# Moving the spread of a reciprocal behind the transposes in a two-layer attention CIN kernel

**Trace summary.** How to read it: one execution, slowest core, us unless ns; L and a number is a source line. 1 busy time by engine, 2 the same in 40 slices (tenths; PEclk the granted TensorE clock), 3 DMA queues, 4 the chain that set the end, 5 groups by cost and what they waited for, 6 DMA issues and landing times.

```text
span 2537.0 us, 105619 instructions
## 1 busy us (share of the span) xinstructions
PE 2489.6 (98%) x35456; PEld 2040.0 (80%) x35456; DVE 2050.1 (81%) x2459; ACT 1788.9 (71%) x4223; POOL 2077.1 (82%) x1721
## 2 busy tenths in 40 slices
PE   5999999999999999999999999999999999999899
PEld 4788888888888888888888888888888888888599
DVE  7888888888888888888888888888888888888710
ACT  3777777777777777777777777777777777777522
POOL 3998989899898989889898989889898889888100
PEclk9999999999999999999999999999999999999999
DMA  4422222222222222222222222222222222223395
GB/s 149 122 60 62 54 66 54 62 60 59 61 58 64 52 63 59 60 60 60 62 54 66 54 60 60 61 61 58 62 54 66 54 62 60 59 61 100 70 232 106
DMA packets 420895, 178.20 MB, mean 70 GB/s; under 512 B 343152, under 2 KB 419952, under 8 KB 420080
## 3 DMA queue, kind: packets, MB, share of 16 engines
q1 hardware_dynamic: 420848, 177.55, 30.6%
HBM read 96.59 MB, written 80.77 MB: 70 GB/s over the span
## 4 chain that ended last, share of the span: by engine, by line
PE 96%; DVE 2%; SPq 1%; ACT 0%; DMA 0%; POOL 0%; issue 0%; DVEq 0%; POOLq 0%
PE psM L451 23%; PE psA L373 20%; PE psS L391 18%; PE psZ L422 13%; PE psB L405 6%; PE psZ L443 4%; PE psZ L427 3%; PE psM L443 3%; PE psM L477 2%; PE psA L477 1%; PE psS L462 1%; PE psA L492 1%; SPq L318 0%; DMA arg<-z_dram 0%; ACT E L612 0%
## 5 line engine op out<-in xcount | busy, mean ns | idle before, releaser
L612 ACT ACTIVATE E<-psA 128x400 f32<-128x400 f32 x2560 | 1173.2, 516 | 378.5 <-PE psA L373 378.1
L903 DVE TENSOR_TENSOR E<-E,psB 128x2000 f32<-128x2000 f32 x512 | 1119.4, 2228 | 105.7 <-PE psB L405 103.7
L451 PE MATMUL psM<-cw_sb,y0T 124*128 124x200 f32 (+1 forms) x3328 | 740.8, 343 | 0.0
L373 PE MATMUL psA<-q_st,a_diag 128*128 128x200 bf16 x5120 | 688.2, 253 | 6.1 <-ACT E L612 3.8
L373 PEld LDWEIGHTS psA<-q_st,a_diag 128*128 128x128 bf16 x5120 | 494.9, 120 | 151.7 <-issue 85.1
L451 PEld LDWEIGHTS psM<-cw_sb,y0T 124*128 124x128 f32 (+1 forms) x3328 | 532.3, 191 | 14.5
L391 PE MATMUL psS<-E,ones_f 128*32 128x200 f32 x10240 | 484.1, 334 | 0.8 <-ACT E L612 0.8
L772 POOL TENSOR_TENSOR arg<-arg,s 128x1600 f32<-128x1600 f32 x124 | 451.9, 3645 | 9.7
L770 POOL TENSOR_TENSOR arg<-arg,rec 128x1600 f32<-128x1600 f32 x124 | 357.4, 2882 | 69.8 <-DVE rec L849 69.8
L422 PE MATMUL psZ<-E,v_st 128*32 128x200 f32 x8192 | 393.6, 333 | 0.3 <-DVE E L903 0.3
L391 PEld LDWEIGHTS psS<-E,ones_f 128*32 128x32 f32 x10240 | 308.5, 110 | 100.9 <-ACT E L612 1.0
(11 more groups left out here) (58 smaller groups left out, 2477.7 us busy)
## 6 DMA issues: line engine op xcount, KB each, us to landing
q_st<-q_parts SPq DMA_DIRECT2D x256, 200.0 KB, 3.6
a_diag<-a_parts SPq DMA_DIRECT2D x2048, 3.8 KB
q_parts<-q_out SPq DMA_DIRECT2D x128, 250.0 KB, 2.0
E<-z_dram SPq DMA_DIRECT2D x64, 250.0 KB, 9.4
q_parts<-q_out SPq DMA_DIRECT2D x128, 100.0 KB, 2.0
z_dram<-zS SPq DMA_DIRECT2D x512, 25.0 KB, 1.5
out<-ks SPq DMA_DIRECT2D x512, 0.8 KB
z_dram<-zS SPq DMA_DIRECT2D x512, 12.5 KB, 1.4
```

The costliest lines, as they stand in the source:

```text
L373: mm = nc.tensor.matmul(psA[:, bank, j * G:(j + 1) * G], a_diag[:, s, u, :, fa], q_st[:, s, u, :], start=True, stop=True)
L451: mm = nc.tensor.matmul(psM[:, 0:J], y0T[0:n, c, :], cw0_sb[0:n, c, :], start=i == 0, stop=i == NCH0 - 1)
L612: nc.scalar.activation(E[:, e, c // 2, (c % 2) * 2 * G:(c % 2 + 1) * 2 * G], psA[:, ARG_BANK[c], 0:2 * G], ACT.Exp).then_inc(exp_done, 1)
L903: v.tensor_tensor(x, x, psB[:, :, p * G:(p + 1) * G].unsqueeze(1).to_broadcast((P, FA, 2, G)), ALU.mult).then_inc(norm_done, 1)
```

**Old kernel.**

| | before |
|---|---|
| median of 3 runs | 2539.87 us |
| profiled execution, own time | 2538.8 us |
| its span | 2537.0 us |
| granted TensorE clock | 0.998 |
| TensorE matmul busy | 2489.6 us (98%) |
| GpSimd busy | 2077.1 us (82%) |
| VectorE busy | 2050.1 us (81%) |
| ScalarE busy | 1788.9 us (71%) |
| TensorE share of the chain that ended last | 96% |

**Computes.**

```python
def _cin(inputs, params):            # inputs (512, 40, 32)
    res, outs = inputs, []
    for wq, wk, wv, cw in params:    # cw (1, 40*40, 200), then (1, 40*200, 200)
        x0_wk = inputs * wk
        x0_wv = inputs * wv
        xi_wq = res * wq
        phi = einsum('bfk,bgk->bkfg', x0_wk, xi_wq)
        alpha = softmax(phi, axis=2)
        x = alpha * transpose(x0_wv, (0, 2, 1))[:, :, :, None]
        out = einsum('bkc,cj->bjk', x.reshape(B, K, -1), cw[0])
        outs.append(out)
        res = out
    return concatenate(outs, axis=1).sum(axis=-1)
```

**Modification.** In the first half of a body, `spread(t - 1, 0)` stood behind rounds 0 and 1 of the transposes and in front of chunk 6. It now stands behind round 3, directly in front of the first part of the product. In the body of the last tile (`ends(t)`), where there are no transposes, it stays in its place. No other engine's program changes.

```diff
@@ -544,9 +544,8 @@
                         if live(T):
                             l0_transpose(T, 0)
                             l0_transpose(T, 1)
-                        if live(t - 1):
+                        if ends(t):
                             spread(t - 1, 0)
-                        if ends(t):
                             first_rounds(2)
                         chunks(6)
                         if live(T):
@@ -554,6 +553,8 @@
                         chunks(7)
                         if live(T):
                             l0_transpose(T, 3)
+                        if live(t - 1) and not ends(t):
+                            spread(t - 1, 0)
                         if live(T):
                             l0_product(T, 0, 2)
                         chunks(8)
```

**Predicted.** TensorE was taken to bound the kernel at 18.44 us a tile; 0.57 us more in about 124 tiles made 71 us, less a few for start and end, so 2608 us, 8 times in 10 between 2575 and 2626 us.

**Effect.** Change in run time: +3.1%.

| | before | after |
|---|---|---|
| median | 2539.73 us (4 runs, 2539.1 to 2540.49) | 2617.55 us (4 runs, 2616.16 to 2618.36) |
| ratio to before | | 1.0308, 95% interval 1.0295 to 1.032 |
| profiled span | 2537.0 us | 2616.2 us |
| granted clock | 0.998 | 0.997 |
| tile to tile, mean of three long stretches | 18.44 us | 19.08 us |

The kernel is 77.8 us slower. The page of the kernel after: the busy times of the engines (PEld is TensorE's weight loads, POOL is GpSimd), and the chain that ended last by engine.

The account below looks back on a forecast made before the run.

Parts of the forecast that it names:

- ScalarE's copies don't come earlier: Before rounds 2 and 3: ScalarE's copies, behind the psZ copy and two exponentials, are not brought forward by taking the spread away.
- The wait that appears: Behind chunk 6: round 2 waits about 0.4 us for the first copy; round 3 can't start before about 1218.90.
- The gain in front of the spread: Four transposes before the spread take 0.54 us, not 0.44, awaiting VectorE's reciprocal; the change removes this 0.10 us.
- The size: At the product: start at about 1220.0 in place of 1219.43, 0.57 us a tile, about 124 tiles, 71 us.
- VectorE and GpSimd stay covered: VectorE's normalisation starts 1.5 us later, ends at 1224.5, before the sum at about 1224.7; GpSimd's later start is covered.
- The other side: At rounds 2 and 3: banks free early, no wait, only 0.10 us goes, 124 times: 2527 us; faster by over 0.2%: 0.07.

**Why the prediction was right about the size and wrong in one step.**

**The main cause.** The kernel got 77.8 us slower (2539.73 to 2617.55 us) because the spread's 0.62 us of TensorE work (the matmuls that multiply the reciprocal back to 128 rows) had filled the time in which ScalarE copies the first two rounds of transposes (rounds 0 and 1) out of the banks psM and psZ, and behind round 3 it no longer does. Rounds 2 and 3 write into these banks again. TensorE now stands still in front of round 2 for 0.49 us and in front of round 3 for 0.17 us, each round starting 0.06 us after the end of the copy that frees its bank, and then has the spread to do all the same. From the first round to the product that makes 3.22 us in place of 2.57, and 19.08 us for a tile in place of 18.44. The smaller terms nearly cancel: 0.08 us by which rounds 2 and 3 are slower behind a wait and 0.06 us because the spread delays the product more than it delayed a chunk, against 0.14 us of a wait for the third copy, which the kernel before had and the spread now covers. With the spread moved to just behind chunk 6, ahead of round 2, the kernel took 2536.23 us, like the kernel before (ratio 0.9991, 0.9981 to 1.0001); with the new order kept and those two copies cut to a quarter, 2550.97 us. With the copies cut in the old order it took 2523.07 us, so 15.4 us of gain by the cut were there without the change, against 65.3 us with it.

**ScalarE's copies don't come earlier: right.** They were said to be held by ScalarE's own queue, a copy of psZ that waits for TensorE's sum and two exponentials. The first copy starts 0.87 us behind the first round before and after, the second 1.33 us; in the tile whose first round starts at 1217.99, that round's records end at 1218.59 and the copy of it starts at 1218.86, behind two exponentials that started at 1218.08.

**The wait that appears: right.** Round 2 was to wait about 0.4 us for the first copy (0.49 measured), and round 3 to start no earlier than 2.04 us behind the first round (2.02 measured).

**The gain in front of the spread: wrong.** The prediction took the 0.10 us by which four transposes last longer when the spread follows them for a wait for VectorE's last part of the reciprocal, which ended 0.06 us before the spread, and counted it as removed. The trace itself names that part as the releaser of the spread's first weight load. But the gap in front of this load is as long where the part has long been ready. First the kernel before, then the new order with the two copies cut, where the part ended at 1223.07:

```profile
1217.83 0.46 PEld L405 LDWEIGHTS psB<-r_part,bck 64*128 64x128 bf16 x12 [0.18 <-DVE r_part L897]
1224.21 0.46 PEld L405 LDWEIGHTS psB<-r_part,bck 64*128 64x128 bf16 x12 [0.17 <-issue]
```

It is an entry cost of the spread and moved with it. After the change the fourth round takes 0.58 us in front of the spread, although that part had been ready for 1.68 us (1218.91 against 1220.59). With the spread behind chunk 6, it is chunk 6 that takes 0.27 us in place of 0.17, the part again being ready, and nothing was gained. That the program waits for semaphores there is not enough to explain it: round 0 has three such waits, and its first weight load still starts 0.09 us ahead of its first matmul (1216.77 against 1216.86). The spread's matmuls use 64 rows of the array, its neighbours here 124 or 128. The Trainium skill has a rule for this in "TensorEngine Tiling (Array Packing)", Key Properties: changing the tiling mode drains TensorE. By that rule, the surcharge belongs to the change of mode and goes wherever the spread goes; the 0.10 us in three places agrees. No run changed the rows that the spread uses, so this reason is argued and not shown; the cost itself is shown.

**The size: near, 68 us for 77.8.** The forecast of 2608 us was 0.57 us for each of about 124 tiles, 71 us, less a few for the start and the end. The sum put 0.49 us for the fourth round; it took 0.58 (0.10 for the entry cost of the spread, less 0.05 for a short wait that the old 0.49 held, plus 0.04 for a slower start after the wait). The round started 0.02 us earlier than put. But for rounding, that is the difference in one tile's growth, which measured 0.65 us; 77.8 us are 120 times that.

**VectorE and GpSimd stay covered: right.** VectorE's normalisation started 3.34 us behind the first round in place of 1.71, and the sum that needs it waited 1.2 us in the whole run against 0.3. In the tile of the kernel after whose first round starts at 1217.99, the normalisation ends at 1225.71 and the sum starts at 1225.90, which leaves the 0.2 us that were forecast. A direct test says the same: with the two copies cut the normalisation still started 1.1 us later than before, and the loss was 12.5 us. GpSimd was taken as covered without a number; TensorE waited 1.1 us for it in the whole run, before and after.

**The other side.** The case in which the copies free the banks early enough, 2527 us, would have needed them, in the tile whose first round starts at 1217.99, to end by about 1218.97 and 1219.25 (0.06 us before rounds 2 and 3 could start without a wait). Behind the copy of psZ and the exponentials they end at 1219.46 and 1219.95. No run moved the copies ahead of the exponentials. And the 0.10 us that this case counted as gained was not there to gain.

The Trainium skill says in "Perfetto Trace Analysis", Optimizing Tensor Performance, Matmuls, that independent groups should go round different PSUM banks so that the copying of one overlaps the next group's matmuls. The traces agree: with two banks for four rounds that overlap existed only as long as other work, the spread, stood between them.

**What to carry to other kernels.**

On a saturated engine, an instruction group also serves as the time in which another engine empties a buffer. Before moving one away, read the end of the copy that frees the buffer against the start of the next write (here 0.12 us for 0.62 us of work taken out, and 0.06 of the 0.12 pass between a copy's end and the start that it releases in any case), and ask what that copy itself waits for: its place in its own engine's queue, not the data, can be what fixes it. And before counting the extra time in front of a group as a wait, look whether it is also there where the data has long been ready.

**What the runs showed that was not expected.**

- A spread costs about 0.10 us on entry from matmuls of 124 or 128 rows, wherever it stood: 0.27 for 0.17 us behind chunk 6 or chunk 7, and 0.53 for 0.44 us behind four transposes in the kernel with the new order and short copies. On the way out, the next group takes 0.03 us more if it is a chunk (0.20 for 0.17), 0.05 if it is round 3 (0.49 for 0.44), and 0.09 if it is the product (0.78 for 0.69).
- The kernel before, with TensorE 98% busy, still lost 0.14 us a tile to a wait for ScalarE's third copy. It hid in a longer record of the first product matmuls (0.94 in place of 0.85 us for four), with no idle time printed beside it; only the run with shorter copies in the old order, at 2523.07 us, brought it out.
- The first group behind a wait also takes longer: the single transpose of round 2 takes 0.15 to 0.16 us to the next start after a wait and 0.11 without one, though a spread just ahead of it does the same (0.16). Both cases have one sign in the weight loads. Undisturbed, a group's first weight load runs ahead of its first matmul (1218.58 against 1218.66 for round 2 before); behind the wait (1219.51 against 1219.52) and behind a spread (1217.55 and 1217.55, with the spread behind chunk 6) it doesn't.
